# A two-layer graph network: one gathered tile in 100 fetched by SyncE instead of GpSimd

## The edit

One tile in each block of four groups is fetched by SyncE: the last tile of the last step of the block's last group. There are 24 blocks in layer 0 (from group 28) and 30 in layer 1 (from group 4). SyncE loads the tile's 128 indices onto one partition, and after each of the next 16 steps reads eight of them into registers and starts eight DMAs of one row each into `side_rows`. When all 128 have landed it copies the tile into its place in `grows`. GpSimd leaves that tile out, waits for the copy ahead of the step's last gather, and counts the step's semaphore up by the missing 16 there. The loops over groups become loops over blocks with four groups unrolled. To find room for the new semaphores, three of the edge split, two of the feature sum and one of the normalisation are merged into others; the order within their engines is the same. `turn` is counted up only.

```diff
@@ -46,8 +46,12 @@
     NR = N + P
     EARLY = 3
     FILL = 8
+    BLOCK, SIDE_STEPS, SIDE_LOAD = 4, 16, 8
+    SIDE_FROM = (FILL + NCH, BLOCK)
+    SIDE_BLOCKS = ((G - 1 - SIDE_FROM[0]) // BLOCK, (G - 1 - SIDE_FROM[1]) // BLOCK)
     NE = EARLY * STEPS
     assert CH == ST and EARLY * TG <= NT
+    assert all(f + BLOCK * n == G - 1 for f, n in zip(SIDE_FROM, SIDE_BLOCKS))
 
     PARTS = 3
     RT = PARTS * PARTS * KE
...
@@ -163,6 +167,8 @@
         idx = sb("idx", [P, STEPS, ST], I32)
         idx_first = sb("idx_first", [P, EARLY, TG], I32)
         grows = sb("grows", [P, STEPS, STC])
+        side_idx = sb("side_idx", [1, P], I32)
+        side_rows = sb("side_rows", [P, C])
         onehot = sb("onehot", [P, STEPS, ST * P])
         onehotT = sb("onehotT", [P, STEPS, ST * P], BF16)
         eas = sb("eas", [P, TG, KE])
...
@@ -246,6 +251,8 @@
         H_done, h_ready = sem("H_done"), sem("h_ready")
         factors_in = [sem(f"factors_in{j}") for j in range(STEPS)]
         P_out = sem("P_out")
+        side_idx_in, side_copied = sem("side_idx_in"), sem("side_copied")
+        side_in = [sem(f"side_in{k}") for k in range(2)]
 
         general_known = sem("general_known")
         gen_v = [sem(f"gen_v{k}") for k in range(2)]
...
@@ -443,6 +450,7 @@
             sp.wait_ge(bases_out, 16)
 
             def load_indices(k, i, j):
+                sp.sem_inc(turn, 1)
                 sp.dma_start(idx[:, j, :], src_v[bass.ds(i, 1), :, j * ST:(j + 1) * ST].rearrange("a p t -> (a p) t"))\
                   .then_inc(idx_in[j], 16)
 
...
@@ -475,8 +483,38 @@
                 sp.dma_start(x_all[0:NP, bass.ds(c * CHC, CHC)], x_v[:, bass.ds(c * CHC, CHC)]).then_inc(xall_in, 16)
                 sp.dma_start(sums_v[0][:, bass.ds(c * CH * C1, CH * C1)], zeros[0:NP, 0:CH * C1]).then_inc(L0.sums_out, 16)
             sp.dma_start(sums[0][N:NR, :], zeros[:, 0:C1]).then_inc(L0.sums_out, 16)
-            with sp.Fori(FILL + NCH, G - 1) as i:
-                queue_group(i)
+            def side_step(k, q, at):
+
+                done = SIDE_BLOCKS[0] * k
+                if at == 0:
+                    after(sp, side_copied, 16 * done + 16 * q)
+                    sp.sem_inc(turn, 1)
+                    with nc.allow_non_contiguous_dma(reason="one index of each partition, once in four groups"):
+                        sp.dma_start(side_idx[:, :], src_v[bass.ds(BLOCK * q + SIDE_FROM[k] + BLOCK - 1, 1), :, TG - 1:TG]
+                                     .rearrange("a p t -> a (p t)")).then_inc(side_idx_in, 16)
+                elif at <= SIDE_STEPS:
+                    if at == 1:
+                        sp.wait_ge(side_idx_in, 16 * (done + 1) + 16 * q)
+                        sp.sem_inc(turn, 1)
+                    p = (at - 1) * SIDE_LOAD
+                    regs = [sp.alloc_register(f"side{k}_{p + m}") for m in range(SIDE_LOAD)]
+                    sp.load(regs, side_idx[0:1, p:p + SIDE_LOAD])
+                    for m in range(SIDE_LOAD):
+                        row = sp.snap(regs[m], donate=True, min_val=0, max_val=N - 1)
+                        sp.dma_start(side_rows[p + m:p + m + 1, :], srows[k][bass.ds(row, 1), :]).then_inc(side_in[k], 16)
+                elif at == (SIDE_STEPS + 1, SIDE_STEPS + 3)[k]:
+                    sp.wait_ge(side_in[k], 16 * P + 16 * P * q)
+                    sp.dma_start(grows[:, STEPS - 1, (ST - 1) * C:], side_rows[:, :]).then_inc(side_copied, 16)
+
+            with sp.Fori(0, SIDE_BLOCKS[0]) as q:
+                for r in range(BLOCK):
+                    i = BLOCK * q + SIDE_FROM[0] + r
+                    for j in range(STEPS):
+                        enqueue(i, j, True)
+                        side_step(0, q, STEPS * r + j)
+                    for j in range(STEPS - LAG, STEPS):
+                        sp.wait_ge(stored[j], 16 * (i + 1))
+                        load_indices(0, i + 1, j)
             for j in range(STEPS):
                 enqueue(G - 1, j, False)
 
...
@@ -562,7 +600,7 @@
             sp.dma_start(h1_win, h1_dram[bass.ds(base, P), :]).then_inc(L1.win_in, 16)
             load_window(1)
 
-            def refill(i, first, end, store, more):
+            def refill(i, first, end, store, more, side=lambda j: None):
 
                 for j in range(STEPS):
 
...
@@ -581,11 +619,14 @@
                         load_window(i + 1)
                     if j == 4 and store:
                         store_end(i - 3)
+                    side(j)
 
             refill(1, True, False, False, True)
             refill(2, False, True, False, True)
-            with sp.Fori(3, G - 1) as i:
-                refill(i, False, True, True, True)
+            refill(3, False, True, True, True)
+            with sp.Fori(0, SIDE_BLOCKS[1]) as q:
+                for r in range(BLOCK):
+                    refill(BLOCK * q + SIDE_FROM[1] + r, False, True, True, True, lambda j: side_step(1, q, STEPS * r + j))
             refill(G - 1, False, True, True, False)
             sp.wait_ge(P_out, ONE + STEPS * (G - 1))
             load_factors(G - 1, STEPS - 1)
...
@@ -663,7 +704,8 @@
                 for b in range(2):
                     pool.wait_ge(u_out[b], 16 * (NCH // 2) * (k + 1))
                 LOADS = (1 - EARLY, G - EARLY + 1)[k]
-                with pool.Fori(EARLY * (1 - k), G) as i:
+
+                def gather_group(i, side_block=None):
                     pool.wait_ge(idx_in[0], 16 * LOADS + 16 * i)
                     pool.sem_inc(turn, 1)
                     for j in range(STEPS):
...
@@ -671,10 +713,21 @@
                             pool.wait_ge(u_out[1], 16 * (NCH // 2) * (k + 1))
 
                             pool.wait_ge(idx_in[j], 16 * LOADS + 16 * i)
-                        for t in range(ST):
+                        own = ST - 1 if side_block is not None and j == STEPS - 1 else ST
+                        for t in range(own):
+                            if own < ST and t == own - 1:
+                                pool.wait_ge(side_copied, 16 * (SIDE_BLOCKS[0] * k + 1) + 16 * side_block)
+                                pool.sem_inc(turn, 1)
                             pool.indirect_dma_start(
                                 out=grows[:, j, t * C:(t + 1) * C], out_offset=None, in_=srows[k],
-                                in_offset=bass.IndirectOffsetOnAxis(ap=idx[:, j, t:t + 1], axis=0)).then_inc(gathered[j], 16)
+                                in_offset=bass.IndirectOffsetOnAxis(ap=idx[:, j, t:t + 1], axis=0))                              .then_inc(gathered[j], 16 if t < own - 1 else 16 * (1 + ST - own))
+
+                with pool.Fori(EARLY * (1 - k), SIDE_FROM[k]) as i:
+                    gather_group(i)
+                with pool.Fori(0, SIDE_BLOCKS[k]) as q:
+                    for r in range(BLOCK):
+                        gather_group(BLOCK * q + SIDE_FROM[k] + r, q if r == BLOCK - 1 else None)
+                gather_group(G - 1)
                 in_general(pool, k, (lambda: pool.wait_ge(L[k].sums_out, 16 * ZEROED[k]), lambda t: general_tile(k, t)))
 
 
...
```

More of the change, by code:

```diff
@@ L216, in build_gnn @@
         ce_ready, ce_done, wc1_ready = sem("ce_ready"), sem("ce_done"), sem("wc1_ready")
-        ea_in, ea_hi, ea_rest, ea_mid, ea_split, eaT_done, eaT_sb = (sem(n) for n in (
-            "ea_in", "ea_hi", "ea_rest", "ea_mid", "ea_split", "eaT_done", "eaT_sb"))
+        ea_in, ea_part, ea_split, eaT_done, eaT_sb = (sem(n) for n in ("ea_in", "ea_part", "ea_split", "eaT_done", "eaT_sb"))
         a_he, a_relu, a_bn, turn, a_mv = (sem(n) for n in ("a_he", "a_relu", "a_bn", "turn", "a_mv"))
         first_rows = [sem(f"first_rows{g}") for g in range(EARLY)]
-        xn_scaled, xn_added, xn_done = (sem(n) for n in ("xn_scaled", "xn_added", "xn_done"))
+        xn_step, xn_done = sem("xn_step"), sem("xn_done")
         class EdgeSems:
@@ L262, in build_gnn @@
         s_in = [sem(f"s_in{m}") for m in range(len(S_PARTS) - 1)]
-        y_scaled, y_added, y_ready = (sem(n) for n in ("y_scaled", "y_added", "y_ready"))
+        y_added, y_ready = sem("y_added"), sem("y_ready")
         h1_out = [sem(f"h1_out{b}") for b in range(2)]
@@ L1519, in split_high @@
                 after(dve, eaT_done, m)
-                step(nc.vector.tensor_copy(ea9[:, :, 0, :, :], beside(eas[:, :, :])), ea_hi, m + 1)
-                nc.vector.tensor_tensor(ea_r[:, :, :], eas[:, :, :], ea9[:, :, 0, 0, :], ALU.subtract).then_inc(ea_rest, 1)
+                step(nc.vector.tensor_copy(ea9[:, :, 0, :, :], beside(eas[:, :, :])), ea_part, 3 * m + 1)
+                nc.vector.tensor_tensor(ea_r[:, :, :], eas[:, :, :], ea9[:, :, 0, 0, :], ALU.subtract).then_inc(ea_part, 1)
             def split_rest(m):
-                dve.wait_ge(ea_rest, m + 1)
-                step(nc.vector.tensor_copy(ea9[:, :, 1, :, :], beside(ea_r[:, :, :])), ea_mid, m + 1)
+                dve.wait_ge(ea_part, 3 * m + 2)
```

(13 more changed lines are left out.)

## The computation

```python
# layer 0, _mlp is relu(h @ W + b), then normalised over all rows
node_feat = _mlp(x, W_node, ...)
edge_feat = _mlp(edge_attr_4, W_edge, ...)
message = _mlp(concatenate([x[src], x[dst], edge_feat], axis=1), W_msg, ...)
x = layernorm(x + segment_sum(message, dst) + node_feat)
# layer 1
e = relu(concatenate([x[src], x[dst]], -1) @ Wm1 + bm1) @ Wm2 + bm2
m = segment_sum(e * edge_attr_96, dst)
h_new = relu(concatenate([x, m], -1) @ Wu1 + bu1) @ Wu2 + bu2
x = layernorm(x + h_new)
```

## The kernel as it stood

| | before |
|---|---|
| median of 3 runs | 8004.44 us (8002.86 to 8007.78) |
| the profiled execution | 8004.89 us, span 8003.1 us, mean granted clock 0.932 |
| TensorE busy | 6839.2 us (85%), 67998 matmuls |
| GpSimd busy | 5965.2 us (75%) |
| VectorE, ScalarE busy | 3750.8 us (47%), 3411.7 us (43%) |
| chain that ended last | GpSimd 66%, its issue gaps the most of another 26%, DMA 6% |
| the gathers on GpSimd | 6175 of 946 ns, 1959.4 us idle before them, 1852.8 us of it "issue" |

### Its profile

How to read it: one execution, slowest core, us unless ns; L and a number is a source line. 1 busy time by engine, 2 the same in 40 slices (tenths; PEclk the granted TensorE clock), 3 DMA queues, 4 the chain that set the end, 5 groups by cost and what they waited for, 6 DMA issues and landing times.

```text
span 8003.1 us, 200076 instructions
## 1 busy us (share of the span) xinstructions
PE 6839.2 (85%) x67998; PEld 6511.8 (81%) x67998; DVE 3750.8 (47%) x8909; ACT 3411.7 (43%) x6092; POOL 5965.2 (75%) x6307
## 2 busy tenths in 40 slices
PE   7777789999999977777678888888888888888888
PEld 7666679999999977777678888888888888888887
DVE  1699977776777744444442232322323232222222
ACT  3577766666666644444332222222222222222222
POOL 7777777777777777777657777777777777777776
PEclk9999999999999988887779999999999999999999
DMA  5433345555555544444333333333333333333332
GB/s 149 128 104 102 97 124 151 151 153 150 152 152 152 151 124 123 124 123 124 117 95 84 84 84 84 85 84 83 85 83 85 84 83 85 84 84 84 84 84 75
DMA packets 802167, 866.86 MB, mean 108 GB/s; under 512 B 425500, under 2 KB 699128, under 8 KB 801878
## 3 DMA queue, kind: packets, MB, share of 16 engines
q0 software_dynamic: 200000, 307.60, 16.1%
q1 hardware_dynamic: 431566, 361.05, 15.5%
q10 hardware_dynamic: 170562, 197.71, 8.9%
HBM read 673.25 MB, written 192.45 MB: 108 GB/s over the span
## 4 chain that ended last, share of the span: by engine, by line
POOL 66%; issue 26%; DMA 6%; PE 1%; POOLq 1%; SPq 0%; DVE 0%; ACT 0%; ACTq 0%; DVEq 0%
POOL grows L675 65%; DMA grows<-source_rows,idx 3%; DMA idx<-in_src 3%; POOL x_all L644 1%; PE ps L713 0%; SPq L455 0%; DMA h_rows<-xs 0%; POOLq L666 0%; PE ps L697 0%; POOLq L673 0%; ACT xT L1070 0%; DMA proj_w<-in_L_gnn_W_msg 0%; DMA h_all<-sums 0%; DMA source_rows<-u_st 0%; SPq L446 0%
## 5 line engine op out<-in xcount | busy, mean ns | idle before, releaser
L675 POOL DMA_INDIRECT grows<-source_rows,idx x6175 | 5843.9, 946 | 1959.4 <-issue 1852.8
L831 PE MATMUL ps<-hm,onehot 128*128 128x97 f32 (+1 forms) x12500 | 1720.5, 287 | 242.1 <-ACT hm L1227 242.0
L831 PEld LDWEIGHTS ps<-hm,onehot 128*128 128x128 f32 x12500 | 1586.1, 202 | 260.2 <-ACT hm L1227 258.6
L984 PE MATMUL ps<-onehotT,win 128*96 128x128 bf16 x9375 | 1128.6, 233 | 538.7 <-DMA grows<-source_rows,idx 532.6
L1653 DVE TENSOR_TENSOR hm<-ps,pre 128x480 f32<-128x480 f32 x625 | 411.2, 658 | 2495.8 <-PE ps L994 2495.8
L1186 ACT COPY onehotT<-ps 128x640 bf16<-128x640 bf16 x1252 | 857.4, 685 | 1407.4 <-PE ps L823 1345.1
L984 PEld LDWEIGHTS ps<-onehotT,win 128*96 128x96 bf16 x9375 | 955.8, 134 | 611.5 <-issue 457.2
L986 PE MATMUL ps<-ident,grows 128*96 128x128 f32 x6250 | 1411.9, 311 | 0.0
L1579 DVE TENSOR_TENSOR onehot<-ps,rel 128x640 f32<-128x640 f32 x1254 | 1030.9, 822 | 211.6 <-PE ps L831 164.8
L1366 ACT ACTIVATE heT<-ps 96x640 f32<-96x640 f32 x625 | 437.0, 699 | 1492.2 <-PE ps L986 1492.2
L1156 ACT ACTIVATE heT<-ps,cols 96x640 f32<-96x640 f32 x1251 | 961.9, 789 | 184.6 <-DVE ea L1526 160.9
(11 more groups left out here) (189 smaller groups left out, 6405.2 us busy)
## 6 DMA issues: line engine op xcount, KB each, us to landing
pre<-gathered_queue ACTq DMA_DIRECT2D x625, 240.0 KB
pre<-in_edge_attr SPq DMA_DIRECT2D x625, 240.0 KB
gathered_queue<-grows SPq DMA_DIRECT2D x610, 240.0 KB
grows<-source_rows,idx POOLq DMA_INDIRECT x6175
idx<-in_src SPq DMA_DIRECT2D x1235, 2.5 KB
eas<-in_edge_attr ACTq DMA_DIRECT2D x251, 50.0 KB
h_all<-h_rows SPq DMA_DIRECT2D x250, 48.0 KB
source_rows<-u_st SPq DMA_DIRECT2D x40, 234.4 KB
```

Source lines behind the costliest of these rows:

```text
L675: pool.indirect_dma_start(out=grows[:, j, t * C:(t + 1) * C], out_offset=None, in_=srows[k], in_offset=bass.IndirectOffsetOnAxis(ap=idx[:, ...
L831: last = nc.tensor.matmul(ps[:, 6, 0:WIDTH[k]], onehot[:, j, t * P:(t + 1) * P], hm[:, j, t, 0:WIDTH[k]], start=False, stop=(j == STEPS - ...
L984: nc.tensor.matmul(o, win[:, m * C:(m + 1) * C], onehotT[:, j, t * P:(t + 1) * P], start=(m == 0), stop=False)
```

## On the chip

The kernel now needs 3.4% more time.

The changed kernel takes 8278.85 us (median of 4 runs, 8274.99 to 8290.02) against 8004.0 us before; the ratio is 1.0344, with an interval of 1.0331 to 1.0357. The gain that was forecast did arrive in layer 0, and layer 1 lost about ten times as much.

A forecast was written before the change was run, and what follows sets the result against it. The prediction took GpSimd's row gathers as the bound: 54 tiles at 1.247 us give 67 us, less a few us for longer loops and waits, so 64 us gained from 8004.0 us; forecast 7940 us, range 7928 to 8090.

The forecast's parts named there:

- What bounds the kernel, and the size of the gain: Both layers: GpSimd's row gathers set the pace at 1.247 us a tile; 54 tiles taken off it save 67 us.
- The room that SyncE had: SyncE's waits in four groups: 97 us in layer 0, room enough; 65 us in layer 1, only just enough.
- What the side tile costs SyncE: SyncE's row transfers: 0.32 us for a one-row load with gap; with register loads and address arithmetic 0.4 to 0.5, 51 to 64 a block.
- The way to be slower that it named: Layer 1: 0.6 us a row needs 77 us where 65 are free, indices late, about 8300 us; chance of slower 0.27.
- The slack of the index loads: SyncE's index loads: some four steps of slack, so a lag within a block is absorbed.
- Loops and the wait for the copy: Longer loops and waits such as GpSimd's for the copy into the gathered rows: a few us lost, leaving 64 us gained.

## Review

### Why the prediction was wrong: SyncE's program, not GpSimd's, set the pace of layer 1

**The main cause.** In layer 1 SyncE ran out of time to execute its own instructions. Four groups must not take it more than the 124.8 us that GpSimd needs for their 100 gathers (123.5 us for the 99 that the change leaves it). Before the change it worked 61 us of them (it waited 1843 of 3600 us); the 128 row DMAs of a block, their register loads, the load of the tile's indices and the copy added 71 us; together 132 us, and with 3 us of remaining waits 134.8 us a block. 30 blocks of 10 us more are the 301 us by which layer 1 grew, and layer 0 gave 30 us back: 271 us. The medians differ by 275 us, the two profiled executions by 270. This sum only says where the time went; two runs show the cause, from both sides. Making SyncE's work lighter, by reading the three window bases of a group from on-chip memory, with every row DMA kept, gave 7937 us. Making it heavier in the kernel before, by nine idle reads a group and no row DMA, gave 8386 us, with the same waits of TensorE for the rows of finished nodes; seven such reads, which left SyncE 4% of its time, cost nothing.

**What bounds the kernel, and the size of the gain: right where SyncE has room.** The prediction took GpSimd's 1.247 us a tile as the pace, and 24 tiles in layer 0 with 30 in layer 1 as 67 us. Layer 1 began 30.6 us earlier (4051.6 in place of 4082.2 us), as 24 tiles give; it began 26.6 us earlier with the side tile in layer 0 alone, and 29.1 with the bases on chip. Layer 1 gave 39 us for its 30 tiles once the bases were read on chip, against 37 by the sum. That in the changed kernel GpSimd would still set the pace of layer 1 was wrong, by the next two steps.

**The room that SyncE had: right.** The prediction read 65 us in four groups of layer 1 from SyncE's waits, and called it only just enough; the stretch of 4300 to 7900 us gives 64.

**What the side tile costs SyncE: the step that failed.** The prediction estimated 0.4 to 0.5 us a row, 51 to 64 us a block, and nothing for the rest of the block's work. The trace has 0.52 us a row, 66 us a block, and SyncE's waits lost 71 us a block, which is 0.55 us for each of 128 rows. The DMA itself was cheaper than the one-row loads taken for it, 0.23 us in place of 0.28. What was too small is what surrounds it: two register instructions and three gaps, 0.18 us, and the register load of 0.72 us for each eight rows, 0.10 us a row. The one-row loads had fixed addresses and followed each other at 0.3 us, with no such instructions between them. Of the other 5 us a block, the DMA that loads the tile's indices takes 0.65 us and the copy 0.56; the rest was not measured apart. The limit was 65 / 128 = 0.51 us a row for all of it, so 0.04 us above the limit turned a gain of 67 us into a loss of 275. An estimate whose upper end touches the limit should have put about as much weight on the far side, and the range ended at 8090 us, far below the time that the prediction itself had worked out for that side.

**The way to be slower that it named: the right mechanism, with a sum that lacks two terms.** It took a row of 0.6 us, 12 us too much in each of 30 blocks, 360 us less the 67 gained, about 8300 us. With the 71 us that a block took, the same sum gives 30 x 6 less 67, about 8117 us (an estimate), where 8279 were measured; that 8300 lies near is in part luck. It deducts the 37 us of layer 1, which cannot be had where SyncE sets the pace, and it leaves SyncE no waits at all, where 3 us a block remained, some 95 us in all. The 30 us that are then missing are about what a room of 64 in place of 65 us makes in 30 blocks.

**The slack of the index loads: true, and not what mattered.** The prediction gave index loads some four steps of slack, which absorb a lag within a block. With all row DMAs and the bases on chip, GpSimd waited 4 us for indices between 4300 and 7900 us, so such lags were absorbed. A lag that grows with every block is not. And the indices, which the adverse case named, were not all that came late: TensorE waited 912 us in all for the rows of finished nodes, which stand behind the row DMAs in SyncE's fixed order, while GpSimd's waits for indices rose from 107 to 525 us.

**Loops and the wait for the copy: right.** The prediction put a few us on longer loops and on GpSimd's wait for the copy of the side tile. With the unrolled loops and all row DMAs kept, and the bases on chip, layer 1 reached GpSimd's pace of 802 gathers in 1000 us, and the wait for the side tile shows 0.3 us in all in the changed kernel.

**The lower clock is a consequence.** The granted clock of TensorE between 6000 and 7000 us was 0.87 in the changed kernel and 0.93 before. It was 0.87 too with nine idle reads, where only SyncE's program differs from the kernel before, and 0.98 with the row DMAs kept and the bases read on chip. At 0.87 TensorE had waits of up to 12.5 us (8.8 with nine idle reads) for the rows of finished nodes; in the other two none there was over 2.5 us.

The Trainium skill, on the page "DMA: Bandwidth & Descriptors", section "Issuing engines are not separate DMA queues", says that starting DMAs from several engines saves only the time the sequencer needs to initiate them, usually small beside the DMA. For one DMA the trace agrees: starting a load of node rows took SyncE 0.34 us, and it had landed 2.0 us after its start. But the part on initiation is what this case turns on: GpSimd was relieved of 1.25 us of issue a tile, and SyncE took on 16 steps of 4.1 us, 66 us, for the same tile. Small beside one DMA was not small in sum, by the 98% of SyncE's time that was occupied.

### What to carry to other kernels

An engine that only issues DMAs has a budget too, and it is read from its waits: span of the stretch less waits is what it works. Add the new work in full, every register load, address instruction and gap between them, not the DMA's own duration; where the sum comes within some per cent of the pace of the engine that binds, treat the outcome as open on both sides, since below the limit the work costs nothing and beyond it every microsecond is paid in each round. And look at what the full engine does already: here three reads of one number from HBM a group, 2.5 us each and 30 us in four groups, took more of SyncE than it lacked. With them on chip the row DMAs pay: both together took 0.86% less than the kernel before (ratio 0.9914, 0.9897 to 0.9930). That all of it is due to the side tile is not shown, as the bases on chip were not tried alone, but the 29 us of layer 0 and 39 of layer 1 in that kernel are close to the 67 of 54 tiles.

### What the runs showed of the hardware

These are SyncE's instructions in the changed kernel (count, ns min/median/max), and last the base read from on-chip memory:

```profile
L504 SPq DMA_DIRECT2D side_rows<-source_rows x6912: 221/228/320, 911.0 to 8203.5; - x198
L501 SPq TENSOR_LOAD <-side_idx x864: 692/727/1358, 909.7 to 8199.6; - x173
L573 SPq TENSOR_LOAD <-window_bases x375: 449/627/942, 4050.4 to 8266.3; - x188
L573 SPq TENSOR_LOAD <-window_bases_ptr x360: 1162/1237/1607, 4163.9 to 8213.3; - x180
...
L573 SPq TENSOR_LOAD <-base_c x375: 271/452/480, 4052.4 to 7927.9; - x188
```

A DMA of one row of 384 bytes with its address from a register holds SyncE's queue for 0.23 us (0.22 to 0.32 over 6912 of them), but two in a row start 0.41 us apart. An eight-register load from on-chip memory took 0.73 us (median), a single one 0.45 us, a single one from HBM 0.63 us, with a load of its pointer ahead of it that took 1.24 us. The pointer costs more than the number, and is what the on-chip read does without. The Trainium skill, on the same page, section "Latency and other measured facts", gives a floor of about 600 ns for such a `tensor_load`. The median from HBM lies near it, at 627 ns, but the shortest there took 449 ns, and the loads of one register from on-chip memory 452 ns (271 the shortest); the measurement decides.

Pointer loads came cheaper in the kernels with many reads: the median was 1.32 us in the kernel before, 1.28 with three more reads a group and 1.08 with seven or nine, where several reads follow directly on one another. A whole read took 2.5 us in the changed kernel and 2.1 us in the one with seven more. Why was not tried.

With seven more reads a group, and with the bases on chip, TensorE's granted clock in layer 1 was 0.97 to 0.99, against 0.93 before, at the same pace of GpSimd. The time did not follow it, as GpSimd bound. Why the clock rose was not tried.
